# A transformer block on eight cores: the layer norm's last steps column by column, seven dummy matmuls for eleven, and the first low half of x ahead of block 0's up weights

## The chip, the cores and the metric

The kernel runs on the 8 cores of one Trainium2 chip. Each core gets its own 256 of the 2048 rows of x and all the weights; the cores share nothing and wait for nobody. The metric is the device time in microseconds (us) of the slowest core, so one late core sets it. TensorE, VectorE, ScalarE, GpSimd and SyncE (PE, DVE, ACT, POOL and SP in the profile) each run their own list of instructions in order and meet at semaphores.

## The reference

```
xn  = (x - mean(x)) / sqrt(var(x) + 1e-5)                # per row of 512
att = small attention per token: q (32 heads x 16), k and v (8 heads x 16) from xn, with biases
h   = silu(xn @ W1.T) * (xn @ W3.T)                      # 1792 wide; W1 gate, W3 up
y   = h @ W2.T                                           # each 128x128 block of W has its own scale
out = x + att + y
```

Products are kept near fp32: every operand is split into a high part (rounded to fp32r) and a low part (the rest), and three products are summed: high by high, high weight by low x, low weight by high x.

## The kernel before, in words

x is two tiles of 128 rows. The 1792 hidden columns are 14 blocks of 128; a block has a gate matrix, an up matrix and a down matrix (each 128 x 512, 256 KB). All DMAs of x and of weights are issued by SyncE in one order: x tile 0, x tile 1, gate of block 0, up of block 0, then blocks 1, 2 and so on; the scales and biases go over ScalarE's queue. There is no planner: every engine's order is written out by hand.

**The start, which the change touches.** VectorE clears small buffers, then `layernorm` (L534): `bn_stats` and `bn_aggr` of tile 0, the negated mean `less_mean` (L544), the same statistics of tile 1 (L546, L548), `half` (L550), the reciprocal `guess` of the standard deviation that ScalarE's `square_roots` made (L552), then one Newton step for both tiles at once: `square` (L554), `newton` (L556), `rstd` (L558). Each of these waits for the one ahead of it (`behind`). VectorE then normalizes tile 1 in two column halves (L564), ScalarE tile 0: it has subtracted the mean in `centre` (L364) and multiplies by rstd in `normalize` (L370). Between `square_roots` and `normalize` ScalarE's list has `copy_scales` (L386), which waits for TensorE's `spread_scales`.

TensorE meanwhile runs dummy matmuls (`warm`, L210) on a cleared buffer: ten, then `spread_scales` (L226, one row of scales spread over 128 partitions), one more dummy, and `spread_biases` (L250). After these it turns xn, 128 x 128 at a time, in `transpose_half` (L220): four transposes for the first half of x's columns, four for the second; in each half tile 1 waits for VectorE's piece and tile 0 for ScalarE's. ScalarE makes the high half of the turned x (`x_hi`, L382), VectorE the low half (`x_lo`, L587), in two halves of columns, each `x_lo` behind its `x_hi`. VectorE's list from there on is: high part of block 0's gate weights (`first_hi(GATE)`, L571), of block 0's up weights (`first_hi(UP)`, L571 again, behind their DMA), `x_lo(0)`, `x_lo(1)`, scaling of block 1's gate weights (`scale_matrix(1, GATE)`, L594), then four instructions for the low part of block 0's up weights (`first_up_lo`, L580).

GpSimd makes low parts of weights. Its first one for block 1 (L515) waits until all four of `first_up_lo` are done and until ScalarE has made block 1's high gate part (L390). TensorE's `first_two_gates_and_up` (L265) takes, four matmuls at a time (L260), block 0's gate high by x high, up high by x high, gate high by x low, gate low by x high, up high by x low, block 1's gate high by x high, block 0's up low by x high, block 1's gate high by x low, and last block 1's gate low by x high, which waits for GpSimd's L515. From there it goes on block by block: 12 matmuls of gate, 12 of up, 6 of down.

Of the kernel before, what the change touches and what calls it, by code (L numbers as in the profile page):

```python
# [8 lines left out]
ALU = mybir.AluOpType  # L9
ACT = mybir.ActivationFunctionType  # L10
# [2 lines left out]
CORES = 8  # L13
P = 128
EPS = 1e-5
WARM_UP, WARM_UP_MORE = 10, 1
GATE, UP, DOWN = 0, 1, 2


def fused_block(nc: bass.Bass, x, scales, biases, wq, wkv_all, w_all, out):  # L20
    T, E = x.shape
    NBLK, _, MATS, _ = w_all.shape
    KB = E // P
    TILES = T // P
# [23 lines left out]
    EXP_STEP = 8  # L48


    LN_STEPS = ["stats0", "moments0", "less_mean0", "stats1", "moments1", "half", "guess", "square", "newton", "rstd"]


    VALUES_READ = 10
# [19 lines left out]
    with ExitStack() as ctx:  # L74
        def sb(name, shape, dt=F32):
            return ctx.enter_context(nc.sbuf_tensor(name, shape, dt))
# [4 lines left out]
        def sem(name):  # L81
# [30 lines left out]
        att_out = sb("att_out", [P, TILES, DH])  # L112
        stats = sb("stats", [P, TILES, 6])
        mean_var = sb("mean_var", [P, TILES, 2])
        less_mean = sb("less_mean", [P, 1])
        half, std, guess, square, newton, rstd = (
            sb(s, [P, TILES]) for s in ("half", "std", "guess", "square", "newton", "rstd"))
        eps = sb("eps", [P, 1])
        warm = sb("warm", [P, 2])
        touched = sb("touched", [16, 16])  # L120
# [86 lines left out]
        def _(pe):  # L207
# [42 lines left out]
                pe.matmul(keys_values_queries_of(0), ones[:], bias_raw[:], start=True, stop=True  # L250
                          ).then_inc(bias_spread, 1)

            def gate_up_products(n, m, w, xt, first=False, final=False):
                ps_m, done = (ps_g, g_done) if m == GATE else (ps_u, u_done)
                for kb in range(KB):
                    if n == 0 and xt is xT_hi and m == GATE and first:
                        pe.wait_ge(xhi_done, kb // (KB // 2) + 1)
                    if n == 0 and xt is xT_lo and m == GATE:
                        pe.wait_ge(xlo_done, kb // (KB // 2) + 1)
                    last = pe.matmul(ps_m[:, n % 2, 0:T], w[:, n % GU_RING, m, kb * P:(kb + 1) * P], xt[:, kb, :],  # L260
                                     start=first and kb == 0, stop=final and kb == KB - 1)
                if final:
                    last.then_inc(done, 1)

            def first_two_gates_and_up():  # L265

                pe.wait_ge(first_hi_done, 1)
                gate_up_products(0, GATE, gu_hi, xT_hi, first=True)
                pe.wait_ge(first_hi_done, 2)
                gate_up_products(0, UP, gu_hi, xT_hi, first=True)  # L270
                gate_up_products(0, GATE, gu_hi, xT_lo)
                pe.wait_ge(gu_lo_done, 1)
                gate_up_products(0, GATE, gu_lo, xT_hi, final=True)
                gate_up_products(0, UP, gu_hi, xT_lo)
                pe.wait_ge(gu_hi_done, hi_count(1, GATE))
                gate_up_products(1, GATE, gu_hi, xT_hi, first=True)
                pe.wait_ge(up0_lo_done, KB)
                gate_up_products(0, UP, gu_lo, xT_hi, final=True)
                gate_up_products(1, GATE, gu_hi, xT_lo)
                pe.wait_ge(gu_lo_done, lo_count(1, GATE))  # L280
                gate_up_products(1, GATE, gu_lo, xT_hi, final=True)
# [50 lines left out]
            pe.wait_ge(warm_up_set, 1)  # L332
            warm(WARM_UP)
            spread_scales()
            warm(WARM_UP_MORE)
            spread_biases()
            pe.wait_ge(ident_set, 1)
            for half in range(2):
# [17 lines left out]
        def _(act):  # L356
# [3 lines left out]

            def centre():

                act.wait_ge(ln_ops, LN_STEPS.index("less_mean0") + 1)
                nc.scalar.activation(xn[:, 0], acc[:, 0], ACT.Identity, bias=less_mean[:]).then_inc(centred, 1)  # L364

            def normalize():
                act.wait_ge(centred, 1)
                act.wait_ge(ln_ops, LN_STEPS.index("rstd") + 1)
                for cols in COL_HALVES:
                    nc.scalar.mul(xn[:, 0, cols], xn[:, 0, cols], rstd[:, 0:1]).then_inc(xn_act_done, 1)  # L370

# [161 lines left out]
        def _(dve):  # L533
            def layernorm():  # L534
# [5 lines left out]
                nc.vector.bn_stats(stats[:, 0], acc[:, 0]).then_inc(ln_ops, 1)  # L540
                behind("stats0")
                nc.vector.bn_aggr(mean_var[:, 0], stats[:, 0]).then_inc(ln_ops, 1)
                behind("moments0")
                nc.vector.tensor_scalar(less_mean[:], mean_var[:, 0, 0:1], -1.0, None, ALU.mult).then_inc(ln_ops, 1)  # L544
                dve.wait_ge(x_in[1], 16)
                nc.vector.bn_stats(stats[:, 1], acc[:, 1]).then_inc(ln_ops, 1)  # L546
                behind("stats1")
                nc.vector.bn_aggr(mean_var[:, 1], stats[:, 1]).then_inc(ln_ops, 1)  # L548
                behind("moments1")
                nc.vector.tensor_scalar(half[:], mean_var[:, :, 1], EPS, -0.5, ALU.add, ALU.mult).then_inc(ln_ops, 1)  # L550
                dve.wait_ge(sqrt_done, 1)
                nc.vector.reciprocal(guess[:], std[:]).then_inc(ln_ops, 1)  # L552
                behind("guess")
                nc.vector.tensor_tensor(square[:], guess[:], guess[:], ALU.mult).then_inc(ln_ops, 1)  # L554
                behind("half", "square")
                nc.vector.tensor_tensor(newton[:], square[:], half[:], ALU.mult).then_inc(ln_ops, 1)  # L556
                behind("newton")
                nc.vector.scalar_tensor_tensor(rstd[:], newton[:], 1.5, guess[:], ALU.add, ALU.mult).then_inc(ln_ops, 1)  # L558

            def normalize():  # L560

                dve.wait_ge(ln_ops, LN_STEPS.index("rstd") + 1)
                for cols in COL_HALVES:
                    nc.vector.tensor_scalar(xn[:, 1, cols], acc[:, 1, cols], mean_var[:, 1, 0:1], rstd[:, 1:2],  # L564
                                            ALU.subtract, ALU.mult).then_inc(xn_dve_done, 1)
# [150 lines left out]
            layernorm()  # L716
            normalize()
            first_hi(GATE)
            first_hi(UP)
            x_lo(0)  # L720
            x_lo(1)
            scale_matrix(1, GATE)
            first_up_lo()
# [80 lines left out]
```

## Time and profile before

| | us |
|---|---|
| median of three runs | 78.47 |
| lowest and highest | 78.36 and 78.66 |
| the profiled execution's own time | 78.4 |
| its span, slowest core (core 1) | 76.6 |
| spans of the eight cores | 76.0 to 76.6 |
| busy, slowest core: PE, DVE, POOL, ACT | 71.5, 66.3, 56.0, 52.2 |

The span runs from the first to the last instruction of a core, and about 1.8 us of the time lie outside it. The page says how busy each engine was. The list of waits says who ended an engine's idle time. A timeline has instructions in order of time, equal neighbours merged: start, duration, engine, line, operation, what is written and read, count, and in brackets the idle time ahead with what ended it. PE's rows show a matmul from its start to its modelled end, so the step from one row's start to the next tells more than a duration.

### The profile page before, as it was taken

Reading aid. Unit: us, or ns where it says so; the run is one execution under the profiler, and the core shown is the slowest. Engines: PE = TensorE matmul, PEld = TensorE weight load, DVE = VectorE, ACT = ScalarE, POOL = GpSimd, SP = SyncE. Lnnn points to the kernel's source line nnn. Section 1 sums busy time; section 2 is a strip of 40 time slices with the busy share of each in tenths; the row PEclk is TensorE's granted clock in tenths of the full one; section 3 lists DMA queues with packets and bytes.
Section 4 is the critical chain, followed back from the end, with each engine's and each line's share of the span. In section 5 each row is a group of like instructions: output and inputs, shape, how many; then the busy total and the mean of one; then the engine's idle time right before and its main releaser. Section 6 shows DMA issues by size and latency. Waiting matters only on the chain.

```text
span 76.6 us, 1380 instructions; the slowest of 8 cores (76.0 to 76.6 us)
## 1 busy us (share of the span) xinstructions
PE 71.5 (93%) x473; PEld 64.4 (84%) x473; DVE 66.3 (86%) x98; ACT 52.2 (68%) x111; POOL 56.0 (73%) x38
## 2 busy tenths in 40 slices
PE   0999899999999999999999999999999999999950
PEld 0337699899998999899999989898999989898840
DVE  5198799994699599999999999699999999997660
ACT  0843794989528817959698695999964979992000
POOL 1000916999999797798896969789499999999000
DMA  0888999999999999999999900000000000000034
GB/s 7 272 168 251 351 275 284 355 291 332 352 335 371 347 361 326 314 317 322 347 324 272 261 36 0 0 0 0 9 0 0 0 0 0 0 9 0 0 133 141
DMA packets 5232, 13.72 MB, mean 179 GB/s; under 512 B 613, under 2 KB 874, under 8 KB 5098
## 3 DMA queue, kind: packets, MB, share of 16 engines
q1 hardware_dynamic: 5184, 13.63, 55.4%
q8 instruction: 4, 0.07, 0.3%
q14 instruction: 2, 0.02, 0.1%
q10 hardware_dynamic: 42, 0.01, 0.1%
HBM read 13.12 MB, written 0.52 MB: 178 GB/s over the span
## 4 chain that ended last, share of the span: by engine, by line
PE 93%; DVE 2%; ACT 1%; issue 1%
PE ps_g L260 27%; PE ps_u L260 26%; PE ps_y L306 23%; PE ps_g L210 6%; PE ps_kv L244 3%; PE ps_g L244 3%; PE ps_scale L306 1%; PE ps_kv L306 1%; PE ps_kv L250 1%; ACT xT_hi L382 1%; PE ps_scale L226 1%; PE ps_y L220 1%; DVE acc L761 1%; DVE bias_raw L712 0%; DVE warm_up L715 0%
## 5 line engine op out<-in xcount | busy, mean ns | idle before, releaser
L488 POOL TENSOR_TENSOR gu_lo<-w_raw,gu_hi 128x1024 fp32r<-128x1024 f32 x10 | 24.5, 2454 | 1.2 <-DVE wqkv_lo L628 0.6
L493 POOL TENSOR_TENSOR dn_lo<-w_raw,dn_hi 128x512 fp32r<-128x512 f32 x14 | 19.3, 1383 | 4.3 <-ACT dn_hi L413 4.2
L396 ACT CAST gu_hi<-w_raw 128x1024 fp32r<-128x1024 f32 x10 | 10.5, 1051 | 4.3 <-DVE w_raw L600 4.3
L600 DVE TENSOR_TENSOR w_raw<-w_raw,ps_scale 128x1024 f32<-128x1024 f32 x10 | 12.0, 1213 | 0.0
L403 ACT ACTIVATE w_raw<-w_raw,scale 128x128 f32<-128x128 f32 x36 | 11.6, 402 | 0.0
L306 PE MATMUL ps_y<-dn_hi,h_hi 128*128 128x512 f32 x26 | 10.3, 395 | 0.0
L306 PE MATMUL ps_y<-dn_hi,h_lo 128*128 128x512 f32 x26 | 10.3, 395 | 0.0
L306 PE MATMUL ps_y<-dn_lo,h_hi 128*128 128x512 f32 x26 | 10.1, 389 | 0.0
L260 PEld LDWEIGHTS ps_g<-xT_hi,gu_hi 128*128 128x128 f32 x56 | 8.4, 189 | 1.5 <-DVE gu_hi L571 0.5
L260 PE MATMUL ps_g<-xT_hi,gu_hi 128*128 128x256 f32 x56 | 9.2, 285 | 0.3 <-ACT xT_hi L382 0.3
L515 POOL TENSOR_TENSOR gu_lo<-w_raw,gu_hi 128x512 fp32r<-128x512 f32 x6 | 7.7, 1311 | 2.3 <-DVE gu_lo L580 2.3
L260 PE MATMUL ps_g<-xT_hi,gu_lo 128*128 128x256 f32 x56 | 9.1, 285 | 0.0
L260 PE MATMUL ps_u<-xT_lo,gu_hi 128*128 128x256 f32 x56 | 9.0, 283 | 0.0
L260 PE MATMUL ps_u<-xT_hi,gu_lo 128*128 128x256 f32 x56 | 9.0, 283 | 0.0
L260 PE MATMUL ps_u<-xT_hi,gu_hi 128*128 128x256 f32 x56 | 9.0, 283 | 0.0
L260 PE MATMUL ps_g<-xT_lo,gu_hi 128*128 128x256 f32 x56 | 9.0, 283 | 0.0
L413 ACT CAST dn_hi<-w_raw 128x512 fp32r<-128x512 f32 x14 | 8.6, 622 | 0.3
L424 ACT ACTIVATE gate<-ps_g 128x256 f32<-128x256 f32 x14 | 5.4, 383 | 3.9 <-PE ps_g L260 3.8
L260 PEld LDWEIGHTS ps_g<-xT_hi,gu_lo 128*128 128x128 f32 x56 | 7.7, 192 | 0.2 <-POOL gu_lo L515 0.2
L260 PEld LDWEIGHTS ps_u<-xT_lo,gu_hi 128*128 128x128 f32 x56 | 7.7, 192 | 0.0
L260 PEld LDWEIGHTS ps_u<-xT_hi,gu_lo 128*128 128x128 f32 x56 | 7.7, 192 | 0.0
L260 PEld LDWEIGHTS ps_u<-xT_hi,gu_hi 128*128 128x128 f32 x56 | 7.7, 192 | 0.0
(108 smaller groups left out, 134.6 us busy)
## 6 DMA issues: line engine op xcount, KB each, us to landing
w_raw<-w_all SPq DMA_DIRECT2D x13, 512.0 KB, 15.3
w_raw<-w_all SPq DMA_DIRECT2D x16, 256.0 KB, 15.0
wq_raw<-wq SPq DMA_DIRECT2D x1, 1024.0 KB, 13.5
acc<-x SPq DMA_DIRECT2D x2, 256.0 KB, 3.0
wkv<-wkv_all SPq DMA_DIRECT2D x1, 512.0 KB, 10.7
out<-acc SPq DMA_DIRECT2D x1, 256.0 KB, 2.3
out<-acc SPq DMA_DIRECT2D x2, 128.0 KB, 2.1
touched<-w_all ACTq DMA_DIRECT2D x1, 1.0 KB, 2.4
```

Of the source, the lines that this page charges most:

```text
L210: pe.matmul(ps_g[:, 0, :], warm_up[:, 0:P], warm_up[:], start=True, stop=True)
L244: last = pe.matmul(to, a[:, kb, cols], w[:, kb].rearrange("p m n -> p (m n)"), start=(i == 0), stop=(i == len(parts) - 1))
L260: last = pe.matmul(ps_m[:, n % 2, 0:T], w[:, n % GU_RING, m, kb * P:(kb + 1) * P], xt[:, kb, :], start=first and kb == 0, stop=final and k ...
L306: last = pe.matmul(to, h[:, t * P:(t + 1) * P], w[:, cols], start=first and i == 0, stop=final and i == 2)
L396: nc.scalar.copy(gu_hi[:, n % GU_RING], w_raw[:, n, GATE:UP + 1]).then_inc(gu_hi_done, 1)
L403: last = nc.scalar.mul(w, w, scale[:, n, s:s + 1])
L413: nc.scalar.copy(dn_hi[:, n % DN_RING], w_raw[:, n, DOWN]).then_inc(dn_hi_done, 1)
L424: nc.scalar.activation(gate[:, n % H_RING], ps_g[:, n % 2, 0:T], ACT.Silu).then_inc(silu_done, 1)
L488: nc.gpsimd.tensor_tensor(gu_lo[:, n % GU_RING], w_raw[:, n, GATE:UP + 1], gu_hi[:, n % GU_RING].bitcast(F32), ALU.subtract).then_inc(gu_l ...
L493: nc.gpsimd.tensor_tensor(dn_lo[:, n % DN_RING], w_raw[:, n, DOWN], dn_hi[:, n % DN_RING].bitcast(F32), ALU.subtract).then_inc(dn_lo_done, 1)
L515: nc.gpsimd.tensor_tensor(gu_lo[:, n, m], w_raw[:, n, m], gu_hi[:, n, m].bitcast(F32), ALU.subtract).then_inc(gu_lo_done, 1)
L600: nc.vector.tensor_tensor(w, w, scale_operand(scale_ps[:, n], 0, 2 * KB), ALU.mult).then_inc(gu_scaled, 1)
```

## The change

Four things. Ten dummy matmuls become seven, and the one between scales and biases goes. `less_mean` goes: ScalarE's `centre` computes mean - x from the mean itself with scale -1, and tile 0's rstd gets the opposite sign. `square` goes: newton = (guess * guess) * half is one instruction per tile, and `half`, `newton` and `rstd` are made one column (one tile) at a time; ScalarE waits for the column of tile 0, VectorE for that of tile 1. And VectorE makes `x_lo(0)` ahead of `first_hi(UP)`, while TensorE takes the first two matmuls of gate high by x low ahead of up high by x high.

```diff
@@ -13,7 +13,7 @@
 CORES = 8
 P = 128
 EPS = 1e-5
-WARM_UP, WARM_UP_MORE = 10, 1
+WARM_UP = 7
 GATE, UP, DOWN = 0, 1, 2
 
 
@@ -48,7 +48,7 @@
     EXP_STEP = 8
 
 
-    LN_STEPS = ["stats0", "moments0", "less_mean0", "stats1", "moments1", "half", "guess", "square", "newton", "rstd"]
+    LN_STEPS = ["stats0", "moments0", "stats1", "moments1", "half0", "half1", "guess", "newton0", "newton1", "rstd0", "rstd1"]
 
 
     VALUES_READ = 10
@@ -112,9 +112,7 @@
         att_out = sb("att_out", [P, TILES, DH])
         stats = sb("stats", [P, TILES, 6])
         mean_var = sb("mean_var", [P, TILES, 2])
-        less_mean = sb("less_mean", [P, 1])
-        half, std, guess, square, newton, rstd = (
-            sb(s, [P, TILES]) for s in ("half", "std", "guess", "square", "newton", "rstd"))
+        half, std, guess, newton, rstd = (sb(s, [P, TILES]) for s in ("half", "std", "guess", "newton", "rstd"))
         eps = sb("eps", [P, 1])
         warm = sb("warm", [P, 2])
         touched = sb("touched", [16, 16])
@@ -250,9 +248,9 @@
                 pe.matmul(keys_values_queries_of(0), ones[:], bias_raw[:], start=True, stop=True
                           ).then_inc(bias_spread, 1)
 
-            def gate_up_products(n, m, w, xt, first=False, final=False):
+            def gate_up_products(n, m, w, xt, first=False, final=False, kbs=range(KB)):
                 ps_m, done = (ps_g, g_done) if m == GATE else (ps_u, u_done)
-                for kb in range(KB):
+                for kb in kbs:
                     if n == 0 and xt is xT_hi and m == GATE and first:
                         pe.wait_ge(xhi_done, kb // (KB // 2) + 1)
                     if n == 0 and xt is xT_lo and m == GATE:
@@ -266,9 +264,10 @@
 
                 pe.wait_ge(first_hi_done, 1)
                 gate_up_products(0, GATE, gu_hi, xT_hi, first=True)
+                gate_up_products(0, GATE, gu_hi, xT_lo, kbs=range(0, KB // 2))
                 pe.wait_ge(first_hi_done, 2)
                 gate_up_products(0, UP, gu_hi, xT_hi, first=True)
-                gate_up_products(0, GATE, gu_hi, xT_lo)
+                gate_up_products(0, GATE, gu_hi, xT_lo, kbs=range(KB // 2, KB))
                 pe.wait_ge(gu_lo_done, 1)
                 gate_up_products(0, GATE, gu_lo, xT_hi, final=True)
                 gate_up_products(0, UP, gu_hi, xT_lo)
@@ -332,7 +331,6 @@
             pe.wait_ge(warm_up_set, 1)
             warm(WARM_UP)
             spread_scales()
-            warm(WARM_UP_MORE)
             spread_biases()
             pe.wait_ge(ident_set, 1)
             for half in range(2):
@@ -360,12 +358,13 @@
 
             def centre():
 
-                act.wait_ge(ln_ops, LN_STEPS.index("less_mean0") + 1)
-                nc.scalar.activation(xn[:, 0], acc[:, 0], ACT.Identity, bias=less_mean[:]).then_inc(centred, 1)
+                act.wait_ge(ln_ops, LN_STEPS.index("moments0") + 1)
+                nc.scalar.activation(xn[:, 0], acc[:, 0], ACT.Identity, bias=mean_var[:, 0, 0:1], scale=-1.0
+                                     ).then_inc(centred, 1)
 
             def normalize():
                 act.wait_ge(centred, 1)
-                act.wait_ge(ln_ops, LN_STEPS.index("rstd") + 1)
+                act.wait_ge(ln_ops, LN_STEPS.index("rstd0") + 1)
                 for cols in COL_HALVES:
                     nc.scalar.mul(xn[:, 0, cols], xn[:, 0, cols], rstd[:, 0:1]).then_inc(xn_act_done, 1)
 
@@ -540,26 +539,28 @@
                 nc.vector.bn_stats(stats[:, 0], acc[:, 0]).then_inc(ln_ops, 1)
                 behind("stats0")
                 nc.vector.bn_aggr(mean_var[:, 0], stats[:, 0]).then_inc(ln_ops, 1)
-                behind("moments0")
-                nc.vector.tensor_scalar(less_mean[:], mean_var[:, 0, 0:1], -1.0, None, ALU.mult).then_inc(ln_ops, 1)
                 dve.wait_ge(x_in[1], 16)
                 nc.vector.bn_stats(stats[:, 1], acc[:, 1]).then_inc(ln_ops, 1)
                 behind("stats1")
                 nc.vector.bn_aggr(mean_var[:, 1], stats[:, 1]).then_inc(ln_ops, 1)
                 behind("moments1")
-                nc.vector.tensor_scalar(half[:], mean_var[:, :, 1], EPS, -0.5, ALU.add, ALU.mult).then_inc(ln_ops, 1)
+                for t in range(TILES):
+                    nc.vector.tensor_scalar(half[:, t:t + 1], mean_var[:, t, 1:2], EPS, -0.5 if t else 0.5, ALU.add, ALU.mult
+                                            ).then_inc(ln_ops, 1)
                 dve.wait_ge(sqrt_done, 1)
                 nc.vector.reciprocal(guess[:], std[:]).then_inc(ln_ops, 1)
                 behind("guess")
-                nc.vector.tensor_tensor(square[:], guess[:], guess[:], ALU.mult).then_inc(ln_ops, 1)
-                behind("half", "square")
-                nc.vector.tensor_tensor(newton[:], square[:], half[:], ALU.mult).then_inc(ln_ops, 1)
-                behind("newton")
-                nc.vector.scalar_tensor_tensor(rstd[:], newton[:], 1.5, guess[:], ALU.add, ALU.mult).then_inc(ln_ops, 1)
+                for t in range(TILES):
+                    nc.vector.scalar_tensor_tensor(newton[:, t:t + 1], guess[:, t:t + 1], guess[:, t:t + 1],
+                                                   half[:, t:t + 1], ALU.mult, ALU.mult).then_inc(ln_ops, 1)
+                for t in range(TILES):
+                    behind(f"newton{t}")
+                    nc.vector.scalar_tensor_tensor(rstd[:, t:t + 1], newton[:, t:t + 1], 1.5 if t else -1.5,
+                                                   guess[:, t:t + 1], ALU.add, ALU.mult).then_inc(ln_ops, 1)
 
             def normalize():
 
-                dve.wait_ge(ln_ops, LN_STEPS.index("rstd") + 1)
+                dve.wait_ge(ln_ops, LN_STEPS.index("rstd1") + 1)
                 for cols in COL_HALVES:
                     nc.vector.tensor_scalar(xn[:, 1, cols], acc[:, 1, cols], mean_var[:, 1, 0:1], rstd[:, 1:2],
                                             ALU.subtract, ALU.mult).then_inc(xn_dve_done, 1)
@@ -716,8 +717,8 @@
             layernorm()
             normalize()
             first_hi(GATE)
+            x_lo(0)
             first_hi(UP)
-            x_lo(0)
             x_lo(1)
             scale_matrix(1, GATE)
             first_up_lo()
```

## Rows read from the trace of the kernel before

**Rows 1.** The page: the chain that ended last, share of the span by engine
```profile
PE 93%; DVE 2%; ACT 1%; issue 1%
```
**Rows 2.** Spans of the cores, with the mean granted clock
```profile
core 0: 76.5 us, clock 1.000
core 1: 76.6 us, clock 1.000
...
core 4: 76.3 us, clock 1.000
...
core 6: 76.4 us, clock 1.000
```
**Rows 3.** Waits of core 1, first 20 us: total us, times, longest
```profile
POOL gu_lo L515 <- DVE gu_lo L580: 2.3, 1, 2.3
...
PEld ps_g L260 <- POOL gu_lo L515: 0.2, 1, 0.2
```
**Rows 4.** Timeline of core 1, TensorE: start us, us, engine line op
```profile
2.00 4.45 PE L210 MATMUL ps_g<-warm_up 128*128 128x512 bf16 x10 [2.00 <-DVE warm_up L715]
6.24 0.77 PE L226 MATMUL ps_scale<-scale_row,ones 128*128 128x168 f32 x2
6.80 0.63 PE L210 MATMUL ps_g<-warm_up 128*128 128x512 bf16 x1
7.22 0.92 PE L250 MATMUL ps_kv<-bias_raw,ones 128*128 128x384 f32 x2
7.98 0.60 PE L220 MATMUL ps_y<-ident,xn 128*128 128x128 f32 x4
```
**Rows 5.** Timeline of core 7, TensorE
```profile
2.00 3.71 PE L210 MATMUL ps_g<-warm_up 128*128 128x512 bf16 x10 [2.00 <-DVE warm_up L715]
...
7.43 0.63 PE L220 MATMUL ps_y<-ident,xn 128*128 128x128 f32 x4 [0.57 <-DVE xn L564]
```
**Rows 6.** Timeline of core 7, VectorE
```profile
6.87 0.73 DVE L564 TENSOR_SCALAR xn<-acc,mean_var,rstd 128x256 f32<-128x256 f32 x2
```
**Rows 7.** Timeline of core 0, VectorE, 4 to 12.5 us
```profile
4.27 0.69 DVE L540 BATCH_NORM_STATS2 stats<-acc 128x6 f32<-128x512 f32 x1 [2.33 <-DMA acc<-x]
...
5.21 0.15 DVE L544 TENSOR_SCALAR less_mean<-mean_var 128x1 f32<-128x1 f32 x1
5.28 0.68 DVE L546 BATCH_NORM_STATS2 stats<-acc 128x6 f32<-128x512 f32 x1
...
6.54 0.17 DVE L552 RECIPROCAL guess<-std 128x2 f32<-128x2 f32 x1 [0.16 <-ACT std L359]
...
7.13 0.16 DVE L558 SCALAR_TENSOR_TENSOR rstd<-newton,guess 128x2 f32<-128x2 f32 x1
7.33 0.73 DVE L564 TENSOR_SCALAR xn<-acc,mean_var,rstd 128x256 f32<-128x256 f32 x2
7.99 1.28 DVE L571 TENSOR_TENSOR gu_hi<-w_raw,ps_scale 128x512 fp32r<-128x512 f32 x2
9.24 0.69 DVE L587 TENSOR_TENSOR xT_lo<-ps_y,xT_hi 128x512 fp32r<-128x512 f32 x1
...
11.05 1.14 DVE L580 SCALAR_TENSOR_TENSOR gu_lo<-w_raw,scale,gu_hi 128x128 fp32r<-128x128 f32 x4
```
**Rows 8.** Timeline of core 0, ScalarE
```profile
8.63 0.58 ACT L382 CAST xT_hi<-ps_y 128x512 fp32r<-128x512 f32 x1 [0.32 <-PE ps_y L220]
```
**Rows 9.** Timeline of core 0, GpSimd
```profile
12.26 2.56 POOL L515 TENSOR_TENSOR gu_lo<-w_raw,gu_hi 128x512 fp32r<-128x512 f32 x2 [1.70 <-DVE gu_lo L580]
```
**Rows 10.** Timeline of core 0, TensorE, 12.5 to 16 us
```profile
13.62 0.74 PE L260 MATMUL ps_g<-xT_hi,gu_lo 128*128 128x256 f32 x4
```
**Rows 11.** Timeline of core 1, VectorE
```profile
6.70 0.74 DVE L564 TENSOR_SCALAR xn<-acc,mean_var,rstd 128x256 f32<-128x256 f32 x2
...
8.47 0.69 DVE L571 TENSOR_TENSOR gu_hi<-w_raw,ps_scale 128x512 fp32r<-128x512 f32 x1 [0.33 <-DMA w_raw<-w_all]
9.23 0.69 DVE L587 TENSOR_TENSOR xT_lo<-ps_y,xT_hi 128x512 fp32r<-128x512 f32 x1
```
**Rows 12.** Timeline of core 1, ScalarE
```profile
8.61 0.59 ACT L382 CAST xT_hi<-ps_y 128x512 fp32r<-128x512 f32 x1 [0.47 <-PE ps_y L220]
```

## The prediction

> **What bounds the kernel now.** I read the page's chain first: PE carries 93% of it [rows 1], and behind the start it never stops. So the change can only act through the moment at which TensorE falls into its unbroken run. Second, the spans by core: all eight lie within 0.6 us, core 1 and core 0 last [rows 2]. Each core has to be followed, since the latest sets the time. Third, the waits of the start. Two of them are tied: GpSimd's L515 sits idle until VectorE has finished the low part of block 0's up weights, and TensorE's weight load sits idle until that L515 is done [rows 3]. This is the last wait of TensorE that I find. It sets the end, and not the earlier hole ahead of the first gate matmuls, whatever their lengths.
>
> Followed back on core 0: TensorE starts the low gate matmuls of block 1 at 13.62 [rows 10]. GpSimd started the first of its two L515 at 12.26 [rows 9], 0.07 behind the end of `first_up_lo`, 11.05 + 1.14 = 12.19 [rows 7]. VectorE works without a pause from 9.24, the start of `x_lo(0)`, to 12.19, so 2.95 us. Hence the rule for the whole forecast: **TensorE's run starts 2.95 + 0.07 + 1.36 = 4.38 us behind `x_lo(0)`**, plus whatever VectorE is given to do in between.
>
> `x_lo(0)` in its turn follows x. ScalarE starts `x_hi(0)` at 8.63 and VectorE follows 0.61 later, at 9.24 [rows 7, 8]. `x_hi(0)` starts 8.61 - 7.98 = 0.63 behind the first transpose [rows 4, 12]. What starts the transposes differs by core. On core 7 TensorE has waited 0.57 us for VectorE's xn, and starts 7.43 - 6.87 = 0.56 behind the start of that instruction [rows 5, 6]. On core 1 it has not waited: its own list, ten dummies and what follows, runs to 7.98 without a hole. The ten dummies took to 6.24 there, 0.42 each, which for 512 columns is the 1.2 GHz level; on core 7 the same ten are 3.71 long instead of 4.45, so part of them ran at 2.4 GHz [rows 4, 5]. There are thus cores late by the clock (1) and cores late by their x (core 0, whose first statistics wait 2.33 us for the DMA and start only at 4.27 [rows 7]).
>
> **The change part by part.**
>
> *less_mean.* On core 0 tile 1's statistics start at 5.28, 0.07 behind the start of less_mean at 5.21 [rows 7]. Without it they start at 5.21: -0.07. ScalarE's `centre` starts earlier too, but has ended long before rstd either way; gain nothing there. On core 1 I count no gain from this part.
>
> *The shorter chain.* From guess at 6.54 to rstd at 7.13 are three steps, 0.59, so 0.197 each; from rstd to xn is one more, 0.20 [rows 7]. In the new list tile 0's rstd comes two steps behind guess: -0.20. Tile 1's column comes an instruction later, by 0.07 if an independent one follows at the pace at which 5.28 followed 5.21: net -0.13 for VectorE's xn. The second `half` costs 0.07, hidden under the wait for ScalarE's square root (0.16 idle ahead of guess [rows 7]); without that cover it would cost those 0.07. Bounds for the extra column steps: nothing, or a whole step of 0.20 each where every instruction waits for the end of the one ahead. I take 0.07, since the row of the same engine and of the same size of output shows it.
>
> By the Trainium skill, page "VectorE: DVE Perf Modes", section "The DRAIN you can't avoid", the next VectorE operation does not start until the pipeline of the one before is empty, and one should save operations, not semaphores. By that sentence four column steps would take the place of three and the chain would be longer than before; rows 7 show 5.28 against an end of 5.36 for less_mean, which speaks against it. I keep it as a rival.
>
> *Seven dummies for eleven.* On a core at the low level: 2.00 + 7 x 0.427 = 4.99; scales 0.56 (6.24 to 6.80 [rows 4]) to 5.55; the bias matmuls have 384 columns for 168, so by that estimate 0.56 x 384/168 = 1.28, to 6.83. Before, the list ran to 7.98. On core 1 TensorE is then free before xn is there, which is the gain; on core 0 too. On core 7 it waited already, gain nothing. The scales' and biases' DMAs were hidden under the dummies. In the trace TensorE has the scales at the latest when its ten dummies are through, on core 7 at 2.00 + 3.71 = 5.7 [rows 5]; it now asks for them at 4.99. So between nothing and 0.7 us of waiting, of which up to 0.3 (6.83 to 7.13 on core 1, below) is hidden; ahead of 6.24 nothing shows when they land, and I take nothing. ScalarE's `copy_scales` sat behind these matmuls and now falls under the rstd chain.
>
> *x_lo(0) ahead of first_hi(UP).* This is where it turns. VectorE did the two `first_hi` back to back, 7.99 to 9.27, the second 1.28 - 0.68 = 0.60 behind the first, while x was being turned; `x_lo(0)` then followed at 9.24 with no idle time [rows 7]. The up part lay in a hole of VectorE's and cost nothing. Now VectorE stands idle in that hole, waiting for `x_hi(0)`, and the up part is done behind `x_lo(0)`, inside the 2.95 us that lead to L515: **+0.60**. What it buys is an earlier pair of gate matmuls on TensorE, and TensorE has slack there (it waits at the end of the stage for GpSimd), so nothing. Where up's DMA lands late, the hole could not be used: on core 1 `first_hi(UP)` waited for its data until 8.47 [rows 11].
>
> **The sums.** *Core 0, late by x.* xn on VectorE 7.33 - 0.07 - 0.13 = 7.13; transposes + 0.56 = 7.69 (TensorE is free from 6.83 on); `x_hi(0)` + 0.63 = 8.32; `x_lo(0)` + 0.61 = 8.93, for 9.24: -0.31. Then +0.60 for the up part: TensorE's run starts 0.29 later. Span 76.5 + 0.29 = **76.8**.
>
> *Core 1, late by the clock.* xn 6.70 - 0.13 = 6.57; transposes 7.13; `x_hi(0)` 7.76, and some 0.15 more as the first of them fall before the rise of the clock (the bias matmuls from 7.22 to 7.98 still took more than half of their 1.28), so 7.91; `x_lo(0)` 8.52. Up's data are there by 8.47, the up part follows at 9.12. Against 9.23: -0.71 + 0.60 = -0.11. Span 76.6 - 0.1 = 76.5.
>
> *The six others.* A core that waited for xn already gains only 0.07 + 0.13 = 0.20 and pays up to 0.60, so +0.4 at most. The longest of them is core 6 with 76.4, which at the most reaches core 0's 76.8; core 4 with 76.3 stays at 76.7, and the rest begin no later.
>
> So the slowest core goes from 76.6 to 76.8, and the time from 78.4 to 78.6. The median of the three runs, 78.47, is 0.07 above the profiled execution, within what such runs scatter; I stay at **78.6 us**. Bounds: where the moved instruction costs nothing against before, core 0 gains its 0.31 and core 1 its 0.11, and the time is 78.3, or 78.1 in an execution as far below the rest as the lowest of the three was (78.36 to 78.47). With every column step at 0.20 the sum becomes 78.9 (C).
>
> **The rivals.**
>
> *A: the clock rises later (slower).* On core 1 the low level lasted until after 7.2, with TensorE working without a hole from 2.00 on [rows 4]. In the new list it works from 2.00 to 6.83, stands for 0.3 to 0.9 us until xn is there, and then only turns x. If on some core that hole puts off the rise past 7.69, all eight transposes run at half pace. Four and their last one's way out take 0.60 [rows 4]; an estimate of 0.11 for the step from one to the next at the high level, doubled for four, is 0.4 us more on the way to `x_lo(0)`, on top of core 0's +0.29: 76.5 + 0.7 = 77.2, time 79.0. It decides as soon as one late core of eight is hit. For it: the hole is new on just the cores that warm late. Against it: core 7 rose early in spite of a late start, and the holes of 0.33 to 0.57 ahead of x brought no core down. The Trainium skill, "TensorE: Matmul & The Clock Gate", "Part 4: PE-mode transpose", says that transposes don't count as activity for the clock in the same way; by that the hole would be longer than it looks. No row here shows it. Chance 0.19.
>
> *B: the order costs nothing (faster or same).* If up's DMA lands as late on all limiting cores as on core 1, VectorE could not have filled the hole, and the +0.60 is no loss against before. Then core 0 gains its 0.31 (76.2) and core 1 its 0.11 (76.5): time 78.3, and from some point on, with x early everywhere and the clock up early, below 78.1. Against it: on core 0 the two `first_hi` ran without a wait. Chance 0.19.
>
> *C: column steps serialize.* Each of the extra steps costs 0.20: From guess to VectorE's xn are then five steps for four: +0.20 in place of -0.13, so 0.33 on top of the sum. Core 0 comes to 76.5 + 0.29 + 0.33 = 77.1, time 78.9. Chance 0.08.
>
> **How the numbers follow.** The forecast (78.4 to 78.85, likeliest 78.6) has 0.54; A 0.19, B 0.19, C 0.08. A measurement of this kernel can tell about 0.5%, 0.39 us, from no change: faster means under 78.08, slower over 78.86. Of the forecast 0.04 lie beyond 78.86, of A 0.16, of C 0.05: slower 0.25. Of B 0.07 lie below 78.08, and of the forecast 0.03: faster 0.10. Same is left with 0.65. The range from 78.1 to 79.1 takes in the forecast, most of B and A's price.
>
> **What would show it.** Right: VectorE idle ahead of `x_lo(0)` by 0.3 to 0.5 us on cores that had x late; `x_lo(0)` about 0.3 earlier on core 0's like and `first_up_lo`'s end later than before, measured from the same arrival of x; L515 still the last releaser of TensorE. rstd's first column 0.20 earlier behind guess. No wait of TensorE for scales. Wrong: TensorE's low gate matmuls of block 1 start without a wait for GpSimd, so that its own queue sets the end; transposes 0.2 apart on some core (A); the newton columns 0.16 apart or more (C); no idle time ahead of `x_lo(0)` and the run of TensorE starting earlier than 13.3 (B).

## The result, and the profile after

The changed kernel takes 78.94 us (median of 22 executions, 78.45 to 80.03), the kernel before 78.52 in the same comparison: a ratio of 1.0045, 95% interval 1.0025 to 1.0066. The changed kernel is slower by about 0.35 us, measurably, but by less than the 0.5% that I had set as the line. In some executions, most of those of e1 to e4, e8, e11 and e12 below among them, some cores have a mean granted clock near 0.85 and spans of 81 us and more, and I compare only the executions and cores without this, which I call undisturbed.

The forecast of 78.6 lay in the middle of only one half of the executions. Sorted, eleven of them lie at 78.45 to 78.86 and eleven at 79.03 and above. The kernel before has no such second group: in the same comparison nineteen of its twenty undisturbed executions lie at 78.36 to 78.77 and one at 79.18, and in three later jobs 25 of 26 at 78.18 to 78.80 and one at 79.40.

The profiled execution is one of the upper half, 79.2 us. Its spans by core, with the mean granted clock:

```profile
core 0: 76.2 us, clock 1.000
core 1: 76.3 us, clock 1.000
core 2: 76.9 us, clock 0.995
core 3: 77.4 us, clock 1.000
...
core 6: 76.7 us, clock 1.000
...
```

One core of eight makes the time. The other seven lie at 76.2 to 76.9, where all eight lay at 76.0 to 76.6 before, and core 3 is at 77.4. So there are two things to explain: what happens on an ordinary core, and what on core 3.

**An ordinary core.** Core 0, VectorE's timeline (start us, us, engine line op, count, and in brackets the idle time ahead and what ended it), to be held against [rows 7]:

```profile
3.65 0.69 DVE L539 BATCH_NORM_STATS2 stats<-acc 128x6 f32<-128x512 f32 x1 [1.71 <-DMA acc<-x]
4.38 0.18 DVE L541 BATCH_NORM_AGGREGATE mean_var<-stats 128x2 f32<-128x6 f32 x1
4.47 0.66 DVE L543 BATCH_NORM_STATS2 stats<-acc 128x6 f32<-128x512 f32 x1
5.17 0.18 DVE L545 BATCH_NORM_AGGREGATE mean_var<-stats 128x2 f32<-128x6 f32 x1
5.39 0.21 DVE L548 TENSOR_SCALAR half<-mean_var 128x1 f32<-128x1 f32 x2
5.71 0.17 DVE L551 RECIPROCAL guess<-std 128x2 f32<-128x2 f32 x1
5.92 0.35 DVE L554 SCALAR_TENSOR_TENSOR newton<-guess,half 128x1 f32<-128x1 f32 x2
6.18 0.28 DVE L558 SCALAR_TENSOR_TENSOR rstd<-newton,guess 128x1 f32<-128x1 f32 x2
6.50 0.73 DVE L565 TENSOR_SCALAR xn<-acc,mean_var,rstd 128x256 f32<-128x256 f32 x2
7.15 0.68 DVE L572 TENSOR_TENSOR gu_hi<-w_raw,ps_scale 128x512 fp32r<-128x512 f32 x1
8.34 0.69 DVE L588 TENSOR_TENSOR xT_lo<-ps_y,xT_hi 128x512 fp32r<-128x512 f32 x1 [0.51 <-ACT xT_hi L381]
8.94 0.68 DVE L572 TENSOR_TENSOR gu_hi<-w_raw,ps_scale 128x512 fp32r<-128x512 f32 x1
...
10.73 1.14 DVE L581 SCALAR_TENSOR_TENSOR gu_lo<-w_raw,scale,gu_hi 128x128 fp32r<-128x128 f32 x4
```

The hole that the prediction spoke of is there: VectorE idles 0.51 us ahead of `x_lo(0)` (L588 at 8.34). In [rows 7] this time was filled by `first_hi(UP)`, which now stands at 8.94, behind it. From the start of `x_lo(0)` to the end of `first_up_lo` are now 11.87 - 8.34 = 3.53 us, before 2.95. The first part of GpSimd for block 1 follows at once, and TensorE's unbroken run behind that (core 0, GpSimd, then TensorE; x3 because three such parts follow without a pause):

```profile
11.95 3.81 POOL L514 TENSOR_TENSOR gu_lo<-w_raw,gu_hi 128x512 fp32r<-128x512 f32 x3 [2.23 <-DVE gu_lo L581]
```

```profile
7.05 0.63 PE L218 MATMUL ps_y<-ident,xn 128*128 128x128 f32 x4 [0.47 <-DVE xn L565]
7.52 0.60 PE L218 MATMUL ps_u<-ident,xn 128*128 128x128 f32 x4
...
13.30 0.74 PE L258 MATMUL ps_g<-xT_hi,gu_lo 128*128 128x256 f32 x4
```

13.30 - 8.34 = 4.96 us, where [rows 7, 10] had 13.62 - 9.24 = 4.38: **0.58 us more**, the price of the moved instruction. The transposes start at 7.05 and TensorE has waited 0.47 us for xn, as the dummies no longer hold it up. Counted from the first statistics, so from the arrival of x, `x_lo(0)` starts 8.34 - 3.65 = 4.69 us later, before 9.24 - 4.27 = 4.97: 0.28 gained. TensorE's run starts 13.30 - 3.65 = 9.65 us later, before 9.35, so **0.30 us are lost** in all. Core 0 still ends at 76.2 us, before 76.5, because in this execution its x came 0.62 us earlier.

**Core 3.** The page (of core 3, the slowest) has a new member in its chain, and the chain in order of time says where:

```profile
PE 88%; DMA 6%; ACTq 1%; DVE 1%; issue 0%
```

```profile
1.87 4.44 DMA bias_raw<-biases
6.36 1.65 PE ps_kv L248 x2
```

Against PE's 93% of [rows 1], 6% belong to the DMA of the biases. Core 3's TensorE timeline shows the rest:

```profile
4.95 0.77 PE L224 MATMUL ps_scale<-scale_row,ones 128*128 128x168 f32 x2
6.36 1.65 PE L248 MATMUL ps_kv<-bias_raw,ones 128*128 128x384 f32 x2 [0.64 <-DMA bias_raw<-biases]
7.80 1.06 PE L218 MATMUL ps_y<-ident,xn 128*128 128x128 f32 x4
8.65 1.06 PE L218 MATMUL ps_u<-ident,xn 128*128 128x128 f32 x4
9.62 1.54 PE L258 MATMUL ps_g<-xT_hi,gu_hi 128*128 128x256 f32 x4
```

Seven dummies and the scales are through early; the biases' data land only at 6.3 and TensorE stands for them. The bias matmuls then run at the 1.2 GHz level, and so do all eight transposes: four take 0.85 from row to row (7.80 to 8.65), about twice what they take at the high level (core 0: 7.05 to 7.52). The level is read from this pace. The granted clock of core 3 cannot show it: its record in the trace begins only at 11.0 us (on core 0 at 6.0), and what lies ahead is counted as 1.000. `x_hi(0)` starts 1.10 behind the first transpose for 0.63 in [rows 4, 12], and VectorE's idle time ahead of `x_lo(0)` grows to 1.63 us (ScalarE, then VectorE):

```profile
8.90 0.58 ACT L381 CAST xT_hi<-ps_y 128x512 fp32r<-128x512 f32 x1 [1.49 <-PE ps_y L218]
```

```profile
9.51 0.69 DVE L588 TENSOR_TENSOR xT_lo<-ps_y,xT_hi 128x512 fp32r<-128x512 f32 x1 [1.63 <-ACT xT_hi L381]
```

This core had its xn as early as core 0 (6.56 against 6.50) and ends 1.2 us later. Core 2, the second longest at 76.9, has a part of the same: its first four transposes take 0.71 from row to row, the second four run at the high pace.

```profile
7.34 0.88 PE L218 MATMUL ps_y<-ident,xn 128*128 128x128 f32 x4 [0.34 <-DVE xn L565]
8.05 0.60 PE L218 MATMUL ps_u<-ident,xn 128*128 128x128 f32 x4
```

### The profile page after: what moved, and what is told of

Same layout as the page of the kernel before. It is cut to its first block, busy times and chain, and to the rows that moved or that the text cites. A ratio compares the mean times of both kernels' runs of the same rounds, so it can differ in the third digit from the quotient of the medians.

```text
span 77.4 us, 1373 instructions; the slowest of 8 cores (76.2 to 77.4 us)
## 1 busy us (share of the span) xinstructions
PE 72.1 (93%) x469; PEld 65.0 (84%) x469; DVE 66.0 (85%) x99; ACT 52.3 (68%) x111; POOL 56.0 (72%) x38
## 4 chain that ended last, share of the span: by engine, by line
PE 88%; DMA 6%; ACTq 1%; DVE 1%; issue 0%
PE ps_g L258 27%; PE ps_u L258 26%; PE ps_y L305 23%; DMA bias_raw<-biases 6%; PE ps_kv L242 3%; PE ps_g L242 3%; PE ps_kv L248 2%; PE ps_u L218 1%; PE ps_y L218 1%; PE ps_scale L305 1%; PE ps_kv L305 1%; ACTq L434 1%; DVE acc L762 1%; ACTq L432 1%
## 5 line engine op out<-in xcount | busy, mean ns | idle before, releaser
L258 PE MATMUL ps_g<-xT_hi,gu_hi 128*128 128x256 f32 x56 | 9.8, 296 | 0.0
L258 PEld LDWEIGHTS ps_g<-xT_lo,gu_hi 128*128 128x128 f32 x56 | 7.9, 194 | 0.0
```

## The experiments

Besides times I compare the spans of the undisturbed cores (mean granted clock over 0.97, span under 80 us) and the first 13 us of every profiled core. An average over cores is about 0.3 us under the slowest of eight.

| kernel | mean span of undisturbed cores, 95% interval | cores | undisturbed times |
|---|---|---|---|
| before, three later jobs | 76.38 +- 0.03 | 376 | 78.18 to 79.4 |
| changed | 76.66 +- 0.05 | 176 | 78.45 to 80.03 |
| e1, e8: short chain, seven dummies, old order | 76.25 +- 0.09, 76.34 +- 0.14 | 31, 43 | 78.45; 80.8 |
| e2: only the new order | 76.94 +- 0.09 | 44 | none |
| e3: only seven dummies | 76.31 +- 0.12 | 14 | none |
| e4: only the short chain | 76.39 +- 0.09 | 44 | none |
| e5: changed, eleven dummies | 76.79 +- 0.05 | 94 | 78.63 to 79.12 |
| e6: changed, bias matmul later | 77.85 +- 0.18 | 52 | 80.69 to 80.91 |
| e7: short chain, nine dummies, old order | 76.31 +- 0.07 | 84 | 78.31 to 78.55; 79.01, 79.51 |
| e9: changed, nine dummies | 76.65 +- 0.04 | 94 | 78.44 to 79.08 |
| e10: only TensorE's new order | 76.36 +- 0.06 | 78 | 78.35 to 78.65 |
| e11: before, GpSimd not waiting | 76.26 +- 0.12 | 18 | none |
| e12: e7 with e11 | 76.21 +- 0.10 | 18 | none |

My theory: the moved instruction costs up to 0.6 us on every core, and apart from that the thinner list of TensorE leaves a core at the low level of its clock in half of the executions. Rivals: the order costs nothing; the order itself brings on the late clock; only the wait for biases does.

**e1 and e8, the order put back.**

```diff
-            x_lo(0)
             first_hi(UP)
+            x_lo(0)
             x_lo(1)
...
-                gate_up_products(0, GATE, gu_hi, xT_lo, kbs=range(0, KB // 2))
```

> The changed kernel, but with first_hi(UP) ahead of x_lo(0) on VectorE and gate high by x low in one piece on TensorE, as before (seven dummies and the short chain stay). Theory (the moved instruction costs up to 0.60 us between x_lo(0) and GpSimd's first L515-type instruction; the late clock of single cores comes from the TensorE list): on every core whose up data land early, the start of TensorE's unbroken run comes 0.4 to 0.6 us earlier than in the changed kernel; executions without a late clock take about 78.2 us, those with one core at the low level until 11 us still take about 79.0. Rival (the order costs nothing): same times as the changed kernel, 78.5 to 78.8 and 79.0 to 79.4.

> The same kernel as e1, since the die states of that comparison left one undisturbed execution of it. Theory: 78.2 to 78.45 without a late core, about 79.0 with one; per undisturbed core 0.3 to 0.4 us less than the changed kernel's mean of 76.66.

The mean core is at 76.25 and 76.34, 0.3 to 0.4 below the changed kernel: the order does cost. The limit of 0.97 leaves out one core of each run, at 79.2 and 79.1 us with a mean clock of 0.957; with them it is 76.35 and 76.41, and 0.25 to 0.3. It is less than 0.58 because up's data land near 8.0 us, and in the old order VectorE now meets that wait, since x is turned earlier. Six of e1's eight profiled cores show it, with 0.05 to 0.52 us; this is core 0:

```profile
8.10 0.69 DVE L571 TENSOR_TENSOR gu_hi<-w_raw,ps_scale 128x512 fp32r<-128x512 f32 x1 [0.27 <-DMA w_raw<-w_all]
```

The times decide nothing: one undisturbed execution of e1 at 78.45, above the 78.2 that I expected, and one of e8 at 80.8, in which two cores stood at 77.9 and 79.1 with a mean clock of 0.975 and 0.957.

**e2, only the order.**

```diff
+            x_lo(0)
             first_hi(UP)
-            x_lo(0)
             x_lo(1)
```

and the pair of TensorE's matmuls moved as in the change.

> The kernel before with only the two orders changed (x_lo(0) ahead of first_hi(UP) on VectorE, the first pair of gate high by x low ahead of up on TensorE). Theory: x_lo(0) starts where it did (as it waits for x_hi(0)), and first_up_lo's end moves 0.6 us back on cores whose up data land early: about 79.0 us, +0.5 to +0.6, with no late clock in any execution. Rival (TensorE's slack hides it): 78.5.

76.94 against 76.38: +0.56 per core, give or take 0.1. With no undisturbed execution the expected time stays untested. VectorE on core 0 of e2, with the same shape as in the changed kernel:

```profile
7.39 0.68 DVE L572 TENSOR_TENSOR gu_hi<-w_raw,ps_scale 128x512 fp32r<-128x512 f32 x1
8.59 0.69 DVE L588 TENSOR_TENSOR xT_lo<-ps_y,xT_hi 128x512 fp32r<-128x512 f32 x1 [0.51 <-ACT xT_hi L383]
9.20 0.68 DVE L572 TENSOR_TENSOR gu_hi<-w_raw,ps_scale 128x512 fp32r<-128x512 f32 x1
```

None of its eight profiled cores had transposes at the slow pace, as expected.

**e10, only TensorE's half of it.** VectorE keeps its order.

```diff
                 gate_up_products(0, GATE, gu_hi, xT_hi, first=True)
+                gate_up_products(0, GATE, gu_hi, xT_lo, kbs=range(0, KB // 2))
                 pe.wait_ge(first_hi_done, 2)
                 gate_up_products(0, UP, gu_hi, xT_hi, first=True)
-                gate_up_products(0, GATE, gu_hi, xT_lo)
+                gate_up_products(0, GATE, gu_hi, xT_lo, kbs=range(KB // 2, KB))
```

> The kernel before with only TensorE's order changed (two matmuls of gate high by x low ahead of up high by x high); VectorE keeps first_hi(UP) ahead of x_lo(0). Theory: the 0.55 us that the two orders cost together come from VectorE; TensorE has 0.1 to 0.2 us of slack ahead of GpSimd's first part for block 1, so 78.5, mean per undisturbed core 76.4. Rival (the waits between the small groups of matmuls cost): 76.6 to 76.9.

76.36, ratio 0.9995 (0.9974 to 1.0016): nothing, in time or per core. So, by difference, the whole 0.56 comes from VectorE's list.

**e4, only the chain.** `less_mean` and `square` go, the columns are split; eleven dummies and the old order stay.

> The kernel before with only the shorter chain to rstd. Theory: TensorE's own list (eleven dummies) runs to 7.98 on cores whose clock rises late, so the chain's 0.2 to 0.27 us show only on cores late by their x; slowest core 0 to 0.1 us earlier, 78.4 us, no late clock. Rival (column steps serialize, each 0.20): rstd of tile 0 not earlier behind guess than before, VectorE's xn 0.2 later, 78.6.

76.39 for 76.38: nothing on the mean core. The chain itself does get shorter, but by other steps than I had said (below). On cores 1 and 7 of the profile TensorE's list stands behind it, on core 2 up's data, and on cores 3 and 6 tile 1 of x landed late (its statistics start at 5.62 and 5.43). So this run doesn't measure what the chain is worth.

**e3, only seven dummies.**

```diff
-WARM_UP, WARM_UP_MORE = 10, 1
+WARM_UP = 7
...
-            warm(WARM_UP_MORE)
```

> The kernel before with seven dummies and none between scales and biases; nothing else changed. Theory: the late clock comes from this edit alone (TensorE waits for the biases' data or for xn, and the clock is not up when x is turned), so about half of the executions show one core 0.7 to 1 us longer than the others; the others gain 0.0 to 0.1 us: 78.4 and 79.1. Rival (the moved pair of matmuls or the wait for up's high part lets the clock stay low): no execution with such a core, all at 78.4.

76.31 on 14 cores, too few to tell 0.07 from nothing, and there is no undisturbed execution that could tell the share of late ones. But its profile holds the clearest case of the clock, core 2. First TensorE's timeline, then three stretches of time: start and end, length, busy time and count of PE, PEld, DVE, ACT and POOL, then the granted clock, the DMA share and GB/s:

```profile
5.61 0.91 PE L250 MATMUL ps_kv<-bias_raw,ones 128*128 128x384 f32 x2 [0.35 <-DMA bias_raw<-biases]
8.12 1.08 PE L220 MATMUL ps_y<-ident,xn 128*128 128x128 f32 x4 [1.59 <-DVE xn L563]
9.00 1.06 PE L220 MATMUL ps_u<-ident,xn 128*128 128x128 f32 x4
```

```profile
5.00:8.00 3.00, 1.17 (x4) 0.30 (x3) 2.23 (x10) 1.58 (x4) 0.00 (x0) 1.00 0.96 255
8.10:11.40 3.30, 3.28 (x13) 2.73 (x14) 2.77 (x6) 2.31 (x5) 2.32 (x2) 0.50 1.01 305
11.60:17.00 5.40, 5.40 (x47) 5.40 (x46) 5.40 (x13) 4.42 (x11) 3.87 (x4) 1.00 0.99 334
```

Here the clock had risen early, TensorE then stood 1.59 us for xn, and the clock went back from 1.00 to 0.50, that is from 2.4 to 1.2 GHz, just as the transposes began. So the danger is not only a late rise: a clock that is up can be lost behind a hole, and this needs neither the new order nor the short chain. Not every such hole does it: cores 1 and 5 of the changed kernel waited 1.24 and 1.32 us for xn with the clock up and turned four blocks of x in 0.46 us, at the high level.

**e6, a hole on purpose.** The bias matmul moved behind up high by x low, nothing between scales and transposes.

```diff
             spread_scales()
-            spread_biases()
...
                 gate_up_products(0, UP, gu_hi, xT_lo)
+                spread_biases()
```

> The changed kernel with the bias matmul moved behind up high by x low of block 0, so that TensorE does nothing between the scales (5.5 us) and the transposes (7.1). Theory 1 (it is the hole ahead of the transposes that puts off the clock): cores with transposes 0.21 apart become frequent, some in every execution, 79.2 us and more. Theory 3 (it is the wait for late bias data in particular): no such cores any more, 78.6 to 79.0 with up to 0.5 for the matmul in its new place.

The mean core is at 77.85, and no undisturbed execution is under 80.69: theory 1 holds, theory 3 falls. Five of eight profiled cores have all transposes about 0.21 apart; core 0, which no longer waits for biases, is one of them:

```profile
4.96 0.77 PE L224 MATMUL ps_scale<-scale_row,ones 128*128 128x168 f32 x2
6.87 1.08 PE L218 MATMUL ps_y<-ident,xn 128*128 128x128 f32 x4 [1.14 <-DVE xn L565]
7.74 1.06 PE L218 MATMUL ps_u<-ident,xn 128*128 128x128 f32 x4
```

The other three had the clock up in time and lost it at the first gate matmuls; of core 3 by stretch:

```profile
5.60:8.90 3.30, 1.59 (x12) 1.19 (x11) 2.60 (x10) 2.45 (x7) 1.49 (x2) 1.00 0.98 288
9.00:12.30 3.30, 3.30 (x16) 3.30 (x17) 3.30 (x9) 1.94 (x3) 1.07 (x2) 0.50 1.00 294
```

So it is the hole, whatever makes it; late bias data are one way to it. Part of e6's loss is the bias matmul itself, which now stands in TensorE's busy stage, so its size is not the price of the clock alone. TensorE's own list sets the end here: on core 3 GpSimd's first part for block 1 is done at 13.26, and the matmuls that need it start at 14.71.

**e5, all the dummies back.** The changed kernel with ten and one.

> The changed kernel with the dummies of before (ten, then one between scales and biases). Theory 1 (seven dummies leave TensorE standing ahead of biases and of xn, which puts off the rise of the clock on one core in about half of the executions, +0.6 us there): no core with the transposes 0.21 apart all through, undisturbed executions within 78.6 to 79.0, none bimodal. Cores whose clock rises late pay about 0.5 again, so the faster half may become slower than the changed kernel's 78.6. Theory 2 (the late clock comes from the new order): still cores at 77.2 to 77.6 with transposes 0.21 apart.

No core with the slow pace, no second group: ten of eleven undisturbed executions lie within 78.83 to 79.12, ratio 1.0056 (1.0036 to 1.0076). The late-clock tail is gone, but cores that rise late start their transposes behind a full list again, and every core still pays for the order. On core 3 of this profile VectorE's xn starts at 6.72, and the transposes follow 0.83 later, where they could 0.56 later:

```profile
6.90 0.81 PE L248 MATMUL ps_kv<-bias_raw,ones 128*128 128x384 f32 x2
7.55 0.60 PE L218 MATMUL ps_y<-ident,xn 128*128 128x128 f32 x4
```

The time is about that of the changed kernel, by another way.

**e9 and e7, nine dummies, with the new and the old order.** Eight, the scales, one, the biases.

```diff
-WARM_UP = 7
+WARM_UP, WARM_UP_MORE = 8, 1
...
             spread_scales()
+            warm(WARM_UP_MORE)
             spread_biases()
```

> The changed kernel with nine dummies (eight, the scales, one, the biases): the twin of e7, with the new order on VectorE and TensorE. Theory: no core with a late clock, and per undisturbed core some 0.35 us more than e7's mean of 76.31, about 76.65; time 78.6 to 78.8, where the changed kernel has 78.45 to 78.86 without and 79.0 to 79.5 with a late core. Rival (the new order itself leaves cores at the low level): again a second group at 79.0 to 79.5.

> The short chain, the order of before on VectorE and TensorE, and eight dummies, the scales, one dummy, the biases. Theory: bias data are asked for at 6.4 instead of 5.5 us, so the list has hardly a hole; no late clock, the moved instruction's cost is gone: slowest core 76.4, 78.2 us, faster than both kernels. Rival (TensorE's list is again what starts the transposes on late cores): 78.4 as before.

e9: ratio 1.0012 (0.9981 to 1.0044), nine of eleven undisturbed executions at 78.44 to 78.77, two at 78.99 and 79.08, and no profiled core with the slow pace. With the new order kept, two dummies more leave 2 of 11 executions at 78.99 or more, where the changed kernel has 11 of 22. Few as they are, they speak against the rival that the order leaves cores at the low level, and so do the 24 cores of e2, e5 and e9, none of which has the slow pace with that order. e7 against e9 is the order once more: 76.31 and 76.65 per core. e7's ratio to the kernel before is 0.9992 (0.9965 to 1.0020), so my 78.2, faster than both kernels, missed: five executions lie at 78.31 to 78.55, two at 79.01 and 79.51. In the slowest of them, which was profiled, core 4 waited for its first weights:

```profile
9.22 1.33 DVE L572 TENSOR_TENSOR gu_hi<-w_raw,ps_scale 128x512 fp32r<-128x512 f32 x2 [1.55 <-DMA w_raw<-w_all]
```

That is a late DMA, and not the clock. I had not expected it, and it shows that a core at 77.2 or more is by itself no proof of a late clock.

**Counted over profiles.** With seven dummies and the biases in their place (the changed kernel, e1, e3, e8) 2 of 32 profiled cores turned all of x at the low level; with nine or more (before, e2, e4, e5, e7, e9 to e12) none of 72. Six more of the 32 made the first four transposes wholly or partly at that level, core 2 above among them (0.17 to 0.20 us apart on average, for 0.11 to 0.12), and one of the 72 (0.14, in e12). So the thinner list does bring the low level into the transposes. Two in 32 would hit one core of eight in about 40% of executions (1 - (30/32)^8), near the eleven of 22. It fits, but two cases are few.

A clock that rises late leaves the mean granted clock at 1.000, as on core 3 above, but one that is lost again lowers it: cores 3 and 5 of e6, with one such fall each, have 0.976 and 0.973. Over all executions whose cores are on record, means between 0.95 and 0.98 stand for three cores of the changed kernel (in executions of 79.24, 79.44 and 80.03 us), one of e1, two of e8 and 21 of e6, and for none of a kernel with nine dummies or more. Most likely these are falls. With the profiled execution, four of the eleven slower ones then have the clock as their cause; for the other seven it is not shown, and late DMAs may have a part.

**e11 and e12, is GpSimd's wait the last link?**

```diff
-            pool.wait_ge(up0_lo_done, KB)
             for n in range(1, BY_MATRIX):
```

> The kernel before, GpSimd no longer waiting for first_up_lo ahead of its first part for block 1 (it still waits for ScalarE's high part). Theory (GpSimd's wait for first_up_lo is what TensorE's unbroken run starts behind): GpSimd starts about 0.3 us earlier, TensorE 0.1 to 0.2 us, where its own list becomes the bound: 78.35. Rival (the bound is TensorE's list all along): 78.5; if VectorE and GpSimd slow each other down when they overlap, 78.6.

> e7 (short chain, nine dummies, old order) with e11's edit. Theory: 0.1 to 0.2 us under e7 and under the kernel before: 78.2 to 78.3, mean per undisturbed core 76.15. Rival: the gains don't add, 78.4.

On core 7 of e11 `x_lo(0)` starts at 8.85 and `first_up_lo` ends at 11.79; GpSimd no longer waits for that end, and TensorE comes earlier (GpSimd, then TensorE):

```profile
11.46 1.48 POOL L514 TENSOR_TENSOR gu_lo<-w_raw,gu_hi 128x512 fp32r<-128x512 f32 x1 [1.22 <-ACT gu_hi L390]
```

```profile
12.56 0.64 PE L260 MATMUL ps_g<-xT_lo,gu_hi 128*128 128x256 f32 x4
13.04 0.69 PE L260 MATMUL ps_g<-xT_hi,gu_lo 128*128 128x256 f32 x4
```

13.04 - 8.85 = 4.19 for 4.38 before. GpSimd starts 0.33 us ahead of the end of `first_up_lo` instead of 0.08 behind it, 0.41 earlier, but its instruction took 1.48 for 1.30 while VectorE ran beside it. TensorE gains 0.19, and its matmuls now follow the ones ahead at their own pace of 0.48 (12.56 to 13.04), so its list is the bound. The link is shown. Per core e11 and e12 have 76.26 and 76.21, 0.12 and 0.17 under before, but from 18 cores each, with intervals of 0.12 and 0.10, and without one undisturbed execution, so no time can be given for either. No version was shown to beat the kernel before.

## Why the prediction came out as it did

**The bound: right.** The end follows from GpSimd's first part for block 1, this from `first_up_lo`, this from `x_lo(0)` (e11). On the 86 undisturbed cores of all profiles, whatever the version, the span is 62.8 to 63.2 us longer than the start of block 1's low gate matmuls.

**The moved instruction, +0.60: right.** 0.58 on core 0, 0.56 per core alone (e2), none of it on TensorE (e10). Together with the rest it is 0.34 (e9 against e7), since up's data, and not x, would set the old order there. This is the part of rival B that holds; B as a whole falls.

**Core 0's sum: right.** `x_lo(0)` 0.28 earlier from the same arrival of x, where I had 0.31, and TensorE's run 0.30 later, where I had 0.29. I had called this core late by its x alone, but before the change its transposes waited for TensorE's list too, and 0.10 of the gain is that (7.99 for the 7.33 + 0.56 = 7.89 that xn allowed):

```profile
7.99 0.60 PE L220 MATMUL ps_y<-ident,xn 128*128 128x128 f32 x4
```

**less_mean, -0.07: wrong in size.** Tile 1's statistics followed the start of less_mean by 0.07, so I took that off. But with it gone they start 0.10 behind the *start* of the aggregate (4.38 to 4.47 above), where on core 0 before they stood 0.07 behind less_mean, which itself waited for the aggregate's end (5.28 and 5.21 in [rows 7]). From the first statistics to the reciprocal are now 5.71 - 3.65 = 2.06 us, before 6.54 - 4.27 = 2.27: -0.21.

**The column steps, -0.13 for VectorE: wrong in size.** From guess to xn are 0.79 us as before (5.71 to 6.50; 6.54 to 7.33 in [rows 7]). The two newtons start 0.13 apart and take 0.35 together, where I had taken 0.07 for a second column, and rstd follows 0.26 behind newton's start, for the 0.20 of a step that I had assumed. Only ScalarE's column comes 0.12 earlier behind guess. The columns do overlap, so rival C, with a full step for each, falls as well (0.79, not 0.99). The Trainium skill, "VectorE: DVE Perf Modes", "The DRAIN you can't avoid", has the next operation wait for the pipeline to empty, and adds that one that is not held starts earlier. The rows show the second case: tile 1's statistics start 0.09 before the aggregate ahead of them ends. The two errors, 0.14 too little and 0.13 too much, cancel in the sum, so it is luck that the start of xn fitted.

**Seven dummies: the step that failed.** I took the wait for scales and biases at nothing, within 0 to 0.7. For the scales that held. The biases were asked for at 5.5 and on core 3 came at 6.3. From VectorE's xn to `x_lo(0)` this core takes 9.51 - 6.56 = 2.95 us, core 0 takes 1.84: 1.11 more. Of these, 0.68 lie ahead of the first transpose, which starts at 7.80 where xn allowed 6.56 + 0.56 = 7.12. It waited for the bias matmuls, whose rows span 1.44 us (6.36 to 7.80) at the low level. At the high level they take 0.65 (e5's core 3, 6.90 to 7.55), so by that estimate they would have been through at 7.0, and the late data alone would have cost nothing. The other 0.43 are the slow transposes.

Rival A had only the transposes, at 0.4. This price held (first transpose to `x_hi(0)` 1.10 for 0.63, so 0.47 more than before), but A left out the bias matmuls and put its 0.4 on top of a core whose x is late, and core 3's was early. That its 79.0 comes near the 79.2 of the profiled execution is luck. Late bias data and a clock that goes back were not among the causes that I gave, and the chance of 0.19 was too small: the likeliest time, 78.6, holds for the faster half of the executions, without a core that long. With the two groups about equal the median falls between them, at 78.94. That is above my forecast's own 78.4 to 78.85, and within the range of 78.1 to 79.1 only because the range took in A.

## What to carry to other kernels

An instruction that stands in a hole of its engine costs nothing, as long as its data are there in time; move it behind the wait that made the hole and it costs its spacing on whatever follows (0.56 to 0.58 us here). Dummy matmuls do two things, raise the clock and cover what lands late: before taking some away, look up when each transfer behind them lands on every core, and look on every core for stretches in which TensorE would only wait. When eight cores run and the slowest counts, weigh a rare mishap of one core with eight chances, not with one.

## What the runs showed that I had not expected

The clock can go back before the work has begun in earnest: it reads 1.00 from 5.0 to 8.0 us and 0.50 from 8.1 on, after TensorE had stood 1.59 us (e3), and in e6 1.00 up to 8.9 and 0.50 from 9.0 on, although the transposes had run in between. Of two VectorE instructions without a wait between them the second can start 0.10 us behind the first although that takes 0.18 (4.38 and 4.47 above), but one that waits for the other stands 0.22 behind its start (5.17 and 5.39). And GpSimd's subtraction grew from 1.30 to 1.48 us where it ran beside VectorE's four small instructions (e11).
